# Attention and FFN kernel on eight cores: norm folded into Wo, LN1 statistics in batches, running state kept in PSUM, a new order of the blocks

**Profiler page.** The page is one execution under the profiler, slowest core; times in us unless marked ns, Lnnn a source line. Parts: engine busy times, 40 slices in busy tenths (PEclk is TensorE's granted clock), DMA queues, the critical chain, the costliest instruction groups (busy, mean ns, idle before and its releaser), DMA issues.

```text
span 195.2 us, 4391 instructions; the slowest of 8 cores (190.8 to 195.2 us)
## 1 busy us (share of the span) xinstructions
PE 165.8 (85%) x1642; PEld 118.7 (61%) x1642; DVE 111.9 (57%) x394; ACT 87.2 (45%) x245; POOL 53.6 (27%) x85
## 2 busy tenths in 40 slices
PE   0239799699989898999999999999699998888791
PEld 0114578587878787888887878888444434333451
DVE  2147695969898989885434130800276208736753
ACT  3061785846968677678444654545400003200000
POOL 5011344574757676661413140000000000000000
PEclk9999999969999999999999999999957999979998
DMA  5999910000000000000000002999999970000003
GB/s 82 260 272 290 309 71 5 2 3 0 3 0 2 5 0 5 0 3 0 0 3 0 0 0 59 268 333 304 368 304 338 301 247 4 0 2 3 0 3 107
DMA packets 10740, 19.31 MB, mean 99 GB/s; under 512 B 1200, under 2 KB 7776, under 8 KB 10336
## 3 DMA queue, kind: packets, MB, share of 16 engines
q1 hardware_dynamic: 10368, 18.79, 31.1%
q10 hardware_dynamic: 352, 0.25, 0.6%
HBM read 18.51 MB, written 0.52 MB: 98 GB/s over the span
## 4 chain that ended last, share of the span: by engine, by line
PE 66%; DVE 16%; issue 7%; DMA 5%; POOL 2%; ACT 2%; SPq 1%; DVEq 0%
PE ps_f L763 28%; PE ps_o L763 13%; PE ps_qk L763 6%; PE ps_s L763 6%; DMA w_raw<-wk 5%; PE ps_v L763 4%; DVE reached L1427 3%; PE ps_t L830 3%; PE ps_t L763 2%; DVE xh L1137 2%; DVE stats L1124 1%; PE ps_f L830 1%; DVE flags L1451 1%; POOL rstd L514 1%; DVE state L1348 1%
## 5 line engine op out<-in xcount | busy, mean ns | idle before, releaser
L617 ACT ACTIVATE ps_f<-ps_f 128x512 f32<-128x512 f32 x32 | 18.7, 586 | 22.5 <-PE ps_f L763 22.5
L763 PE MATMUL ps_f<-h_hi,pat_hi 128*128 128x512 f32 x64 | 25.6, 401 | 0.0
L763 PE MATMUL ps_f<-h_hi,pat_lo 128*128 128x512 f32 x64 | 25.0, 391 | 0.0
L763 PE MATMUL ps_f<-h_lo,pat_hi 128*128 128x512 f32 x64 | 25.0, 390 | 0.0
L763 PEld LDWEIGHTS ps_f<-reached,ones_b 128*128 128x128 bf16 x320 | 10.1, 98 | 18.5 <-DVE reached L1427 16.3
L514 POOL TENSOR_TENSOR rstd<-var_eps,nhalf 128x1 f32<-128x1 f32 x24 | 14.0, 591 | 26.2 <-DVE var_eps L1132 26.2
L763 PE MATMUL ps_t<-filler,ones_b 128*128 128x512 bf16 x59 | 19.6, 416 | 0.5 <-ACT oa L755 0.3
L763 PE MATMUL ps_f<-reached,ones_b 128*128 128x15 bf16 x320 | 12.3, 172 | 5.7 <-DVE reached L1427 5.3
L763 PEld LDWEIGHTS ps_f<-h_hi,pat_lo 128*128 128x128 f32 x64 | 12.0, 188 | 2.6
L763 PEld LDWEIGHTS ps_f<-h_hi,pat_hi 128*128 128x128 f32 x64 | 12.0, 188 | 2.4
L763 PEld LDWEIGHTS ps_f<-h_lo,pat_hi 128*128 128x128 f32 x64 | 12.0, 188 | 2.2
(11 more groups left out here) (211 smaller groups left out, 375.3 us busy)
## 6 DMA issues: line engine op xcount, KB each, us to landing
wp_sb<-wp_t SPq DMA_DIRECT2D x2, 4096.0 KB, 24.1
pat_raw<-pat_t SPq DMA_DIRECT2D x1, 2048.0 KB, 10.0
outpat_sb<-outpat SPq DMA_DIRECT2D x1, 2048.0 KB, 16.7
wmod_sb<-wmod SPq DMA_DIRECT2D x1, 1024.0 KB, 9.8
wout_sb<-wout_t SPq DMA_DIRECT2D x1, 1024.0 KB, 15.9
wmod_sb<-wmod SPq DMA_DIRECT2D x1, 512.0 KB, 6.9
x_all<-x SPq DMA_DIRECT2D x1, 512.0 KB, 10.0
pv_sb<-pv SPq DMA_DIRECT2D x1, 512.0 KB, 13.0
```

The lines of the kernel that those rows point to most:

```text
L617: act.activation(ps_f[n % 2][:, :], ps_f[n % 2][:, :], ACT.Gelu, accum_out=acc[:, b, j, half:half + 1]).then_inc(gelu_done, 1)
L763: return pe.matmul(out_ap, lhsT, rhs, start=start, stop=stop, skip_group_check=True)
```

**Old kernel.**

| | before |
|---|---|
| time, median of 3 | 196.09 us |
| profiled execution | 197.09 us |
| its span, slowest of 8 cores | 195.2 us |
| TensorE busy | 165.8 us (85%) |
| VectorE busy | 111.9 us (57%) |
| ScalarE busy | 87.2 us (45%) |
| GpSimd busy | 53.6 us (27%) |

**Reference program.**

```python
h = layernorm(x) * (1 + ca) + sa          # x: (4, 1024, 256); sa..gb from silu(c) @ wmod
q, k = rope(silu(h @ Wq)), rope(silu(h @ Wk)); v = h @ Wv      # 16 heads of 16
energy = einsum('bhnd,bhmd->bhnm', q, k) * tril               # no softmax
out = einsum('bhnm,bhmd->bhnd', energy, v) * sigmoid(h @ Wg1 @ Wg2)
out = (out - mu) / sqrt(var + eps) * ln_w + ln_b
x = x + ga * (out @ Wo)
h = layernorm(x) * (1 + cb) + sb
a = gelu(h @ input_patterns.T).mean(over tokens)              # 2048 patterns
# then three times: top eighth of a vector, a small product with the next matrix
x = x + gb * row                                              # one row for each sequence
```

**Change tried.**

- The norm of the attention output is no longer applied to the tile. Wo, already scaled by ga, is multiplied by ln_w and has its weighted column mean taken away (new matmuls in `fold_norm`, an operation for each half on VectorE); the factor rstd is applied when the product is added to x, and the part of ln_b is added to x by GpSimd beforehand. The tile og is transposed as it is, and z and zT are gone.
- The LN1 statistics have buffers for all tiles and are made in five batches up to step 4.
- The running state is summed by TensorE in PSUM, with 64-column matmuls, and each chunk is masked by VectorE straight into `state_bd`; GpSimd's masking is gone.
- The second FFN group uses a bank of its own (`ps_qk`), and the groups are numbered one later, so that step 10 has four of them. The pattern split is spread over nine steps, and a group waits for its own pieces alone.
- The second gate is spread to rows in step 11, the rest of the modulation is made in step 3, and the blocks of every engine's step stand in another order.
- TensorE gets 14 idle matmuls at the start and 12 behind the first transposes.

```diff
 HALF = 16
-PAT_STEPS = range(4, 10)
+PAT_STEPS = range(4, 13)
 X_PIECES = (1, 2, 4)
+BATCHES = ((0, 1), (1, 2), (2, 4), (4, 6), (6, 8))
...
 LATER = 2 * KT + CH + 3 * P + 2
 FILL_ROUND = 2
+IDLE_FIRST = 14
+IDLE_SECOND = 12
 TAIL_CONSTS = 4
...
         def group_of(step, g):
-            n = GROUPS * (step - FFN_LAG) + g
-            if step < FFN_LAG or n >= B * JIN * 2:
+            n = GROUPS * (step - FFN_LAG) + g - 1
+            if step < FFN_LAG or not 0 <= n < B * JIN * 2:
                 return None
             return n // (JIN * 2), n % JIN, n // JIN % 2, n
+        def group_bank(n):
+            return ps_qk if n == 1 else ps_f[1] if n == 0 else ps_f[n % 2]
...
+        def pat_pieces_of(j):
+            return -(-(j + 1) * P * len(PAT_STEPS) // NIN)
...
-            power(0, 0)
+            def x_power(batch):
+                first, end = BATCHES[batch]
+                pool.wait_ge(x_ve, batch + 1)
+                pool.tensor_tensor(x_rstd[:, first:end], x_var_eps[:, first:end], nhalf[:].broadcast_to((P, end - first)),
+                                   ALU.pow).then_inc(x_rstd_ready, 1)
+            x_power(0)
...
                 t = tiles(step, 4)
                 if t is not None:
-                    power(1, t)
-                t = tiles(step, 1)
-                if t:
+                    pool.wait_ge(yb_ready, 1)
+                    pool.wait_ge(xh_ready, t + 1)
+                    wait(pool, xh3_ready, done(step, 5))
+                    pool.tensor_tensor(x_all[:, t, :], x_all[:, t, :], yb_rows[:], ALU.add).then_inc(xb_ready, 1)
...
+                if step in (3, 4, 5):
+                    x_power(step - 1)
...
-                t = tiles(step, 3)
-                if t is not None:
-                    pool.wait_ge(state_ready, t + 1)
-                    if t == 0:
-                        pool.wait_ge(sel_in, 16)
-                    wait(pool, out_ps, t - 1)
-                    pool.tensor_tensor(state_bd[:, t % 3].rearrange("p s k n -> p (s k) n"),
-                                       state[:, t % 2].rearrange("p s k n -> p (s k) n"),
-                                       diag.unsqueeze(1).broadcast_to((P, 2 * KT, P)), ALU.mult).then_inc(bd_ready, 1)
...
                 if t is not None:
-                    act.wait_ge(zT_ps, t + 1)
-                    if t == 0:
-                        act.wait_ge(sel_in, 16)
+                    act.wait_ge(ogT_ps, t + 1)
                     wait(act, x1T_ps, done(step - 1, 5))
-                    wait(act, z_lo_ready, t)
-                    z_ps = turned(step - 1)
-                    for k in range(KT):
-                        last = act.activation(zT[:, k, :], z_ps[:, E + k * P:E + (k + 1) * P], ACT.Identity,
-                                              scale=ln_sb[:, 0, k:k + 1], bias=ln_sb[:, 1, k:k + 1])
-                    last.then_inc(zT_ready, 1)
+                    wait(act, y_ps, t)
+                    act.activation(z_hi[:].rearrange("p k n -> p (k n)"), turned(step - 1)[:, E:2 * E], ACT.Copy).then_inc(z_hi_ready, 1)
...
+                gelu(step - 1, GROUPS - 1)
...
+                if step == 4:
+                    act.wait_ge(wo_fold_ready, KT)
+                    act.activation(wo_hi[:], wo_raw[:], ACT.Copy).then_inc(wo_hi_ready, 1)
...
+            def run_idle(times):
+                for _ in range(times):
+                    mm(ps_v[:, :], idle_w[:, 0:P], idle_w[:])
+            pe.wait_ge(idle_set, 1)
+            run_idle(IDLE_FIRST)
...
-                mm(ps_f[0][:, 0:E], selrows[0:B, :], gate_rows[0:B, :]).then_inc(gates_ps, 1)
-                pe.wait_ge(gates_ps, 1)
-                mm(ps_f[0][:, E:2 * E], spread[96:96 + B, :], gate_rows[96:96 + B, :]).then_inc(gates_ps, 1)
+                mm(ps_f[1][:, E:2 * E], selrows[0:B, :], gate_rows[0:B, :]).then_inc(gates_ps, 1)
+            def spread_last_gate():
+                pe.wait_ge(blocks_ready[0], NT)
+                mm(ps_s[0][:, 0:E], spread[96:96 + B, :], gate_rows[96:96 + B, :]).then_inc(gates_ps, 1)
+            def fold_norm():
+                pe.wait_ge(wo_ga_ready, 1)
+                pe.wait_ge(lnw_mean_ready, 1)
+                pe.wait_ge(blocks_ready[0], 1)
+                for i, column in enumerate((lnw_mean, ln_sb[:, 1, :])):
+                    for k in range(KT):
+                        last = mm(ps_s[0][:, i * E:(i + 1) * E], column[:, k:k + 1].broadcast_to((P, P)), wo_ga[:, k, :],
+                                  i == 0 and k == 0, k == KT - 1)
+                last.then_inc(fold_ps, 1)
...
+                if n < JIN:
+                    pe.wait_ge(pat_ready[0], pat_pieces_of(j))
+                    pe.wait_ge(pat_ready[1], pat_pieces_of(j))
                 if n == 0:
-                    pe.wait_ge(pat_ready[0], len(PAT_STEPS))
-                    pe.wait_ge(pat_ready[1], len(PAT_STEPS))
-                    pe.wait_ge(wo_ga_ready, 1)
-                    pe.wait_ge(gb_ready, 1)
-                    pe.wait_ge(mod_ready, 4)
+                    pe.wait_ge(z_lo_ready, FFN_LAG - 4)
+                    pe.wait_ge(h3T_ready, FFN_LAG - 5)
                 if n == 1:
-                    pe.wait_ge(zT_ready, FFN_LAG - 4)
-                    pe.wait_ge(h3T_ready, FFN_LAG - 5)
+                    pe.wait_ge(rot_ready, NT)
+                if n == 2:
+                    pe.wait_ge(bd_ready[0], NT)
                 if n % JIN == 0:
                     pe.wait_ge(h3_lo_ready, n // JIN * (TPB // 2) + TPB // 2)
                 wait(pe, gelu_done, n - 1)
@@ -821,7 +867,7 @@
                 toks = slice(half * FREE, (half + 1) * FREE)
                 terms = [(w, a, k) for k in range(KT) for w, a in ((pat_hi, h3_hi), (pat_hi, h3_lo), (pat_lo, h3_hi))]
                 for i, (w, a, k) in enumerate(terms):
-                    last = mm(ps_f[n % 2][:, :], w[:, k, rows], a[:, k, toks], i == 0, i == len(terms) - 1)
+                    last = mm(group_bank(n)[:, :], w[:, k, rows], a[:, k, toks], i == 0, i == len(terms) - 1)
                 last.then_inc(f_ps, 1)
...
-            def state_products(t):
-                for s, rows in enumerate((slice(0, CH), slice(0, P))):
-                    for k in range(KT):
-                        last = mm(ps_o[:, (s * KT + k) * P:(s * KT + k + 1) * P],
-                                  qk_rot[rows, t % 3, E + k * P:E + (k + 1) * P], v_sb[rows, t % 4, k * P:(k + 1) * P])
-                last.then_inc(kv_ps, 1)
+            def state_products(t, chunk):
+                rows = slice(chunk * CH, (chunk + 1) * CH)
+                for k in range(KT):
+                    for h in range(2):
+                        at = slice(k * P + h * CH, k * P + (h + 1) * CH)
+                        last = mm(ps_f[0][h * CH:(h + 1) * CH, k * CH:(k + 1) * CH],
+                                  qk_rot[rows, t % 3, E + at.start:E + at.stop], v_sb[rows, t % 4, at],
+                                  t == 0 and chunk == 0 and k == 0, True)
+                last.then_inc(state_ps[chunk], 1)
...
+                if step == FFN_LAG + 1:
+                    spread_last_gate()
+                if step == 4:
+                    spread_gates()
                 t = tiles(step, 2)
                 if t is not None:
                     pe.wait_ge(xh_ready, t + 1)
...
+                if step == 3:
+                    rest_of_modulation()
+                t = tiles(step, 3)
+                if t is not None:
+                    pe.wait_ge(rot_ready, t + 1)
+                    wait(pe, qkT_ready, t)
+                    wait(pe, hT_ready, done(step, 2))
+                    turn(qk_rot[:, t % 3, :], 2 * KT).then_inc(qkT_ps, 1)
...
+                ffn(step, 2)
+                t = tiles(step, 2)
+                if t is not None:
+                    pe.wait_ge(h_lo_ready, t + 1)
+                    qk_terms(t, 2, len(terms)).then_inc(qk_ps, 1)
+                t = tiles(step, 3)
+                if t is not None:
+                    pe.wait_ge(rot_ready, t + 1)
...
+                    wait(pe, bd_ready[1], t)
...
-                    pe.wait_ge(v_ready, t + 1)
-                    wait(pe, state_ready, t)
-                    wait(pe, og_ready, done(step, 4))
-                    wait(pe, x1_ready, done(step, 5))
-                    state_products(t)
...
                 t = tiles(step, 3)
-                if t is not None:
-                    pe.wait_ge(qkT_ready, t + 1)
-                    head_products(t)
-                ffn(step, 3)
+                if t is not None and t < NT - 1:
+                    pe.wait_ge(bd_ready[0], t + 1)
+                    state_products(t, 1)
                 t = tiles(step, 4)
                 if t is not None:
-                    pe.wait_ge(z_ready, t + 1)
+                    pe.wait_ge(og_ready, t + 1)
                     if t == 0:
                         pe.wait_ge(mod_ready, 4)
-                    wait(pe, zT_ready, t)
```

(137 more changed lines are left out.)

262 lines of the change are left out of this document (104 added, 158 removed).

**After the run.** The edit saved 5.0% of the run time.

The changed kernel takes 186.8 us (median of 4 runs, 186.02 to 186.99) against 196.25 us for the kernel before on the same chip: 9.45 us less, a ratio of 0.9497 with a 95% interval of 0.9457 to 0.9538.

What follows compares the result with a forecast made beforehand. VectorE's in-order queue was taken to bound the middle attention steps, TensorE the steps from the FFN on; gains of 2.7 + 1 + 1.1 + 1 + 1 less 0.8 made 6.0 us, giving 190.1 us, range 186.0 to 194.0.

Steps and rivals of the forecast that it cites:

- three middle steps: Middle attention steps at the 9.39 us pace: each to fall to about 8.5 us, saving 2.7 us over the three.
- the step of the gates: Step 4 of the attention: folding the norm into Wo was to add about 0.8 us there.
- the start: Start of the kernel: 1.1 us from warm qk matmuls plus 1 us from moving the rest of the modulation.
- VectorE's queue sets the pace: Middle attention steps: VectorE's in-order queue, busy 8.85 of 9.39 us, was taken as the limit, with TensorE waiting a little.
- The middle step: Attention step of 9.39 us: about 0.9 us net less VectorE work was to bring it to about 8.5 us.
- The folding of the norm: Folding the norm into Wo: added matmuls, two multiplications and waits in step 4, a cost of about 0.8 us.
- The idle matmuls: At the start: warm qk matmuls, six of which took 3.20 us, would save about 1.1 us.
- Moving the rest of the modulation: At the start: 1.82 us on the chain moves to a place with some idle time, counted as 1 us gained.
- The shorter step 5: Attention step 5, longer than its successors and with a lower granted clock in its slice: may give 1 us.
- The two steps around the start of the FFN: Where the FFN begins and TensorE is the limit: another 1 us.

Runs made afterwards that it cites:

- run 14: Not a label of a run: the words say that TensorE had run 14 idle matmuls, the first group at the start of the changed kernel, which takes 186.8 us.

**Why the prediction was right on the direction and short on the size.**

The kernel was forecast at 190.1 us (186.0 to 194.0) and took 186.8. Faster was right and the range held; the gain was put at 6.0 us and was 9.45. The range held although several terms of the sum were off: three middle steps gave 1.6 us more than forecast and the step of the gates 2.8 us more, and the start gave less than its 2.1 us, which made up for a part.

**The main cause.** Almost all of the gain, 8.6 us of the 10.2 us that core 1's span fell by, lies in six attention steps. Before, each middle step was a loop of TensorE (3.43 us from the attention output to the product with Wo) and VectorE (5.74 us from the update of x to the second mask), 9.38 us in all, with a loop of 9.1 us over the running sum of the state right behind. The change shortens VectorE's stretch of the first loop to 4.17 us, puts the running sum into PSUM, where VectorE only masks it, and it brings TensorE's own work from 8.69 to 7.94 us. The step is now TensorE's work alone, 7.94 us, and TensorE never waits in it. Single parts tried in the kernel before gave little: with less work for VectorE the step was 9.06 us, with another order of its queue 9.21 us and then held by the loop over the running sum, with both 9.18 us, held by a third loop over the head products that the new order itself had lengthened by 0.6 us. No run of the kernel before had all loops shorter than TensorE's work, so how the 1.44 us of a middle step divide between the parts of the change is not shown.

**"VectorE's queue sets the pace" was half right.** The prediction had VectorE's whole in-order queue as the pace of a step. TensorE did wait for VectorE, but for the place of operations in its queue and not for their sum. The prediction added up z (0.68), the state sum (0.68) and the LN1 statistics (0.42) as if each counted in full. With z and the LN1 statistics cut to 16 columns, the kernel before gained 0.3 us a step and ran in 195.25 us; the statistics stood where VectorE was waiting. What did count was what stood between the update of x and the masks: z (0.95 us in the trace) and the later normalisation xh (0.73 us, now 0.40), each lengthened while GpSimd worked at the same time, the wider state sum, and the pattern subtraction.

**The middle step was put at 8.5 us and is 7.94 us.** The prediction took 0.9 us off VectorE's share and stopped there; TensorE's old work less the 0.4 us that it put for the state products would have been 8.3 us. The state products fell by 0.52 us (1.28 to 0.76 us), and this goes with their 64-column weight loads: with 128-column loads kept and the moving columns halved, they fell to 1.17 us only, and the kernel before took 197.15 us and gained nothing. No run isolates the rest of TensorE's 0.75 us. So three steps gave 4.3 us (9.40 + 9.38 + 9.39 less 8.00 + 7.94 + 7.94) where 2.7 were forecast.

**The folding of the norm was to cost 0.8 us in the step of the gates; that step got 2.0 us shorter**, 10.79 to 8.82 us. The prediction counted the added matmuls, and these came out near its price: the step is 0.9 us longer than the next middle ones (8.82 against 7.94 us). It overlooked what the step held before, 1.4 us more than a middle step: the chain from the attention output's gate product over two powers on GpSimd (1.08 us) and the state's masking there (1.27 us, and 0.65 us more to TensorE's start) to the next attention output. This is the largest single miss, 2.8 us.

**The idle matmuls were put at 1.1 us; taking them out costs 0.6 us** (187.41 us), within the spread of the runs. The matmuls do get faster, 628 to 396 ns, and the first six end 1.0 us earlier on average, as forecast. But on the slowest core and on one more the idle matmuls themselves ran at the lower clock (granted clock 0.50) and took 4.1 and 4.4 us instead of 2.75, which used the gain up, and elsewhere part of it was lost to later waits.

**Moving the rest of the modulation was put at 1 us and is worth nothing that can be measured**: put back, the kernel takes 187.73 us with an interval that holds the changed kernel's, and the first masks start no later. The rotation of tile 1 starts 1.2 us earlier than before on average over the cores (26.6 against 27.8 us), 1.3 us on core 1 and 4.1 us on core 0. About 0.6 us of the average is that of the idle matmuls; the cause of the rest stays open.

**The shorter step 5 was put at 1 us.** On core 1 it gave 1.06 us (8.91 to 7.85) at a granted clock of 1.00. On the four cores with a granted clock of 0.86 between 36 and 48 us it gave more (core 3: 10.34 to 7.86 us), and in the changed kernel's profile the clock is 1.00 there on all eight.

**The two steps around the start of the FFN were put at 1 us, and gave 1.1 us.** On core 1 the last of the six steps fell from 8.96 to 7.73 us, and from there to the last GELU it took 53.2 us before and 53.3 us after.

**What to carry to other kernels.**

When two engines are both over 90% busy in a step and neither is full, write down the loop: from a wait of the one, through its queue, to the operation of the other that it releases, and back to the same wait. Only what lies on the loop counts, and a second loop of nearly the same length hides what a single edit is worth; an edit that fails alone may be needed all the same. Before an edit is judged by such a loop, look what it adds to the others. Waits for data that is not there yet belong behind all that is ready.

**What was not expected of the hardware.**

- Low granted clock came in stretches, and each profile of one execution shows them on other cores. With 26 idle matmuls (the changed kernel and two variants of it) they lay between 6 and 30 us, on two to eight of the eight cores; in the kernel before and the six variants that keep its start they lay between 24 and 48 us, on one to six cores (all counted up to 72 us); without idle matmuls the changed kernel had none there, in one execution. So the place goes with the idle matmuls at the start in these runs, and the number of cores is too unsteady to say that leaving out the idle matmuls removes it. The Trainium skill ("TensorE: Matmul & The Clock Gate", section "What's actually happening") describes the low clock as the state of an engine without activity that activity ends; the 628 and 396 ns of the qk matmuls agree. On core 0 of the changed kernel the clock was low between 10.5 and 13 us, with idle matmuls issued without a pause: TensorE had run 14 of them up to 7.0 us and had then stood for about 2 us in all before the second run.
- Halving the moving columns of the state products from 128 to 64 took 13 ns off a matmul (297 to 284 ns) and 0.1 us off eight of them (1.28 to 1.17 us), since their weight loads of 128 columns stayed.
- A power of one column on GpSimd takes 0.55 to 0.6 us on average.
- A normalisation on VectorE (subtract and multiply, from SBUF to SBUF) lasts longer when GpSimd works on two large SBUF tensors at the same time, and then ends just behind GpSimd's operation. In the kernel before, z took 0.95 us and ended 0.15 us after GpSimd's pattern subtraction in step after step, where the same operation took 0.37 to 0.41 us with GpSimd idle or at a power of one column. The later normalisation xh (0.73 us) ended 0.15 us after GpSimd's subtraction for the low part of h (h_lo); in the changed kernel GpSimd stands at that time, and it takes 0.40 us. With z cut to 16 of 256 columns in the kernel before it still lasts until GpSimd is done, at 62.53 us in the step below (state products halved too), and the next normalisation, of 256 columns, is shorter than it:

```profile
61.62 0.91 POOL L562 TENSOR_TENSOR pat_lo<-pat_raw,pat_hi 128x341 fp32r<-128x341 f32 x1
61.92 0.63 DVE L1139 TENSOR_SCALAR z<-og,moments,rstd 128x16 f32<-128x16 f32 x1
62.56 0.38 DVE L1139 TENSOR_SCALAR xh<-x_all,moments,rstd 128x256 f32<-128x256 f32 x1
```
